# Weight loads, PV, V evacuation and expert output re-ordered in an eight-core attention and expert kernel

### What is the reference?

```python
# per core; x is (2048, 2048)
xn = layernorm(x)
q, k, v = (einsum('sd,hed->hse', xn, W) for W in (W_Q, W_K, W_V))    # 16 heads of 128
p  = softmax(where(causal, -1e9, einsum('hse,hme->hsm', q, k) / sqrt(128)))
x  = x + einsum('hse,hde->sd', einsum('hsm,hme->hse', p, v), W_O)
g  = layernorm(x)
logits = g @ Wr.T + br                                             # 8 experts
h  = einsum('nd,erd->ner', g, A)                                   # rank 64
y  = einsum('ner,eor->neo', h, B) / 64
x  = x + y[argmax(logits)] * max(softmax(logits))
```

### What does the change do?

1. V's pair 0 weights and head 0's first Q and K weights and head 1's K weights are loaded with one transfer each instead of eight and four, and x's tiles from 2 on are issued only when the V weights have landed. 2. In steps of a big tile whose only unit is a V unit, ScalarE evacuates V ahead of the exponentials. 3. The PV products of the big pairs 7, 6, 5 and 4 come one step later in heads 0 to 13. 4. In slot 14 head 15's first four K and Q units come first, then V's tiles 8 to 14; tile 15 moves to slot 15. The first two groups of output weights and the first residual tile are loaded in slot 14, the others are spread over slot 15, and the expert weights come at its end. 5. The expert output y of a tile is computed one tile later: `hmT` has two buffers, and three groups of the next tile's output projection come before `experts_in` and the fourth behind it.

```diff
--- before.py
+++ after.py
@@ -25,7 +25,7 @@
 
 ORDER_A = (15, 1, 14, 0, 13, 3, 12, 2, 11, 5, 10, 4, 9, 7, 8, 6)
 ORDER_B = (7, 6, 8, 5, 9, 4, 10, 3, 11, 2, 12, 1, 13, 0, 14, 15)
-PV_A = {7: 5, 0: 7, 6: 9, 1: 11, 5: 13, 2: 15, 4: 17, 3: 19}
+PV_A = {7: 6, 0: 7, 6: 10, 1: 11, 5: 14, 2: 15, 4: 18, 3: 19}
 PV_B = {3: 4, 4: 7, 2: 8, 5: 11, 1: 12, 6: 15, 0: 16, 7: 18}
 LATE = (14, 15)
 QK_SEQ = {0: ((0, 0), (1, 0), (0, 1), (1, 1), (0, 2), (1, 2), (0, 3), (1, 3)),
@@ -100,13 +100,16 @@
 def units_at(h, k):
     units = []
     if h == 15:
-        if k in (0, 1, 4, 6):
-            units.append(("qk", 15, {0: 4, 1: 5, 4: 6, 6: 7}[k]))
+        if k in (0, 1, 5, 7):
+            units.append(("qk", 15, {0: 4, 1: 5, 5: 6, 7: 7}[k]))
+        elif k == 2:
+            units.append(("v", 7, 15))
     elif h == 14:
-        if k < 8:
-            units.append(("v", 7, 8 + k))
-        elif k % 2 == 0:
-            units.append(("qk", 15, k // 2 - 4))
+        tiles = {4: 8, 5: 9, 6: 10, 8: 11, 10: 12, 12: 13, 14: 14}
+        if k < 4:
+            units.append(("qk", 15, k))
+        elif k in tiles:
+            units.append(("v", 7, tiles[k]))
     else:
         if h == 13 and k % 2 == 0:
             units.append(("v", 7, k // 2))
@@ -241,7 +244,7 @@
         wqk = put("wqk", [128, 3, DC, 128], BF16, at_w)
         wvp = put("wvp", [128, DC, 256], BF16, at_w + 12 * KB)
         hm = put("hm", [128, NE, RK], BF16, at_w)
-        hmT = put("hmT", [128, 4, 128], BF16, at_w + 1 * KB)
+        hmT = put("hmT", [128, 2, 4, 128], BF16, at_w + 1 * KB)
         faT = put("faT", [128, DC, ER], BF16, at_w + 4 * KB)
         qT = [put(f"qT{i}", [128, S], BF16, at_qkv[i]) for i in range(2)]
         kT = [put(f"kT{i}", [128, S], BF16, at_qkv[i] + 4 * KB) for i in range(2)]
@@ -329,7 +332,7 @@
             def v_unit(pair, tile):
                 b = claim(("v", pair, tile))
                 if tile == 0:
-                    pe.wait_ge(wv_ld, 128 * (pair + 1))
+                    pe.wait_ge(wv_ld, 16 + 128 * pair)
                 j, c = tile // 4, (tile % 4) * 128
                 for dc in range(DC):
                     mm = pe.matmul(acc[b][:, 0:256], xnT[:, j, dc, c:c+128], wvp[:, dc, :],
@@ -341,7 +344,7 @@
                 b = claim(("qk", head, idx))
                 mat, j = qk_seq(head)[idx]
                 n = 2 * head + mat
-                pe.wait_ge(wqk_ld[n % 3], 64 * (n // 3 + 1))
+                pe.wait_ge(wqk_ld[n % 3], 16 + 64 * (n // 3))
                 for dc in range(DC):
                     mm = pe.matmul(acc[b][:, 0:512], wqk[:, n % 3, dc, :], xnT[:, j, dc, :],
                                    start=(dc == 0), stop=(dc == DC-1))
@@ -436,7 +439,7 @@
                     if i:
                         pe.wait_ge(y_ev, 4 * i + dmc - 3)
                     for q in range(4):
-                        mm = pe.matmul(y_bank[dmc], hmT[:, q, :], fbB[:, q, dmc*512:(dmc+1)*512],
+                        mm = pe.matmul(y_bank[dmc], hmT[:, i % 2, q, :], fbB[:, q, dmc*512:(dmc+1)*512],
                                        start=(q == 0), stop=(q == 3))
                     mm.then_inc(y_mm, 1)
 
@@ -477,13 +480,16 @@
                 if more:
                     out_proj(i + 1, 0)
                     out_proj(i + 1, 1)
+                    out_proj(i + 1, 2)
                 experts_in(i)
                 if more:
-                    out_proj(i + 1, 2)
+                    out_proj(i + 1, 3)
+                elif i:
+                    experts_out(i - 1)
                 experts_turn(i)
-                if more:
-                    out_proj(i + 1, 3)
-                experts_out(i)
+                if more and i:
+                    experts_out(i - 1)
+            experts_out(NT - 1)
 
         @block.vector
         def _(dve):
@@ -591,9 +597,9 @@
 
             def ht_evac(t):
                 dve.wait_ge(ht_mm, t + 1)
-                if t:
-                    dve.wait_ge(y_mm, 4 * t)
-                dve.tensor_copy(hmT[:], sc[2][:, 512:768].bitcast(BF16).rearrange(
+                if t >= 2:
+                    dve.wait_ge(y_mm, 4 * t - 4)
+                dve.tensor_copy(hmT[:, t % 2], sc[2][:, 512:768].bitcast(BF16).rearrange(
                     "p (c e) -> p c e", c=4)).then_inc(ht_ev, 1)
 
             def y_evac(t, dmc):
@@ -619,22 +625,23 @@
             for t in range(NT):
                 more = t + 1 < NT
                 if more:
-                    o_evac(t + 1, 0)
-                    g_stats(t + 1, 0)
-                    o_evac(t + 1, 1)
-                    g_stats(t + 1, 1)
+                    for dmc in range(3):
+                        o_evac(t + 1, dmc)
+                        g_stats(t + 1, dmc)
                 route(t)
                 h_evac(t)
-                if more:
-                    o_evac(t + 1, 2)
-                    g_stats(t + 1, 2)
-                ht_evac(t)
                 if more:
                     o_evac(t + 1, 3)
                     g_stats(t + 1, 3)
                     g_moments(t + 1)
-                for dmc in range(4):
-                    y_evac(t, dmc)
+                    ht_evac(t)
+                if t:
+                    for dmc in range(4):
+                        y_evac(t - 1, dmc)
+                if not more:
+                    ht_evac(t)
+            for dmc in range(4):
+                y_evac(NT - 1, dmc)
 
         @block.scalar
         def _(act):
@@ -699,12 +706,16 @@
             qk_evac(0, 6)
             qk_evac(0, 7)
             for seq in range(256):
+                units = units_at(seq // 16, seq % 16)
+                early = tile_at(seq) >= 8 and len(units) == 1 and units[0][0] == "v"
+                if early:
+                    v_evac(units[0][1], units[0][2])
                 exps(seq)
-                for u in units_at(seq // 16, seq % 16):
-                    if u[0] == "v":
+                for u in units:
+                    if u[0] == "qk":
+                        qk_evac(u[1], u[2])
+                    elif not early:
                         v_evac(u[1], u[2])
-                    else:
-                        qk_evac(u[1], u[2])
                 if seq in PV_AT:
                     z_evac(PV_AT[seq])
             z_evac(126)
@@ -749,6 +760,10 @@
                 pool.dma_start(out=wqk[:, n % 3, 4*q:4*q+4].rearrange("p c e -> p (c e)"),
                                in_=src[n // 2, :, 512*q:512*q+512]).then_inc(wqk_ld[n % 3], 16)
 
+            def load_first(n):
+                src = wq_d if n % 2 else wk_d
+                pool.dma_start(out=wqk[:, n].rearrange("p c e -> p (c e)"), in_=src[n // 2]).then_inc(wqk_ld[n], 16)
+
             def load_v(pair, q):
                 if pair and q == 0:
                     pool.wait_ge(v_mm, 16 * pair)
@@ -792,8 +807,7 @@
             pool.wait_ge(c_idb, 1)
             pool.affine_select(idb[:], ones[:], [[1, 128]], ALU.is_equal, 0.0,
                                base=0, channel_multiplier=-1).then_inc(c_idb, 1)
-            for q in range(8):
-                load_v(0, q)
+            pool.dma_start(out=wvp[:].rearrange("p c e -> p (c e)"), in_=wv_d[0]).then_inc(wv_ld, 16)
             for e in range(NE):
                 pool.memset(desc[:, e:e+1], float(NE - e))
             pool.memset(maskU[:], 0.0).then_inc(c_mask, 1)
@@ -802,13 +816,11 @@
                                base=0, channel_multiplier=1).then_inc(c_mask, 1)
             ln_scale(0)
             ln_scale(1)
-            for q in range(4):
-                load_qk(0, q)
-                load_qk(1, q)
+            load_first(0)
+            load_first(1)
             ln_scale(2)
             ln_scale(3)
-            for q in range(4):
-                load_qk(2, q)
+            load_first(2)
             pool.dma_start(out=wrT[:].rearrange("p c e -> p (c e)"), in_=wr_d).then_inc(wr_ld, 16)
             for t in range(4, NT):
                 ln_scale(t)
@@ -843,29 +855,28 @@
                             cast_wo(casts)
                             casts += 1
             pool.wait_ge(wo_cast, 16 * 64)
+            for k in range(2, 16):
+                at_step(14, k)
+                if k < 6:
+                    load_wo(0, k - 2)
+                elif k < 10:
+                    load_wo(1, k - 6)
+                elif k == 10:
+                    pool.wait_ge(pv_mm, 8 * 14)
+                elif k < 15:
+                    xt_load(0, k - 11)
+            pool.wait_ge(s_mm, 15 * CHUNKS)
             pool.wait_ge(v_mm, 128)
-            for k in range(11, 16):
-                at_step(14, k)
-                if k < 15:
-                    load_wo(0, k - 11)
-                else:
-                    load_wo(1, 0)
-            pool.wait_ge(pv_mm, 8 * 14)
-            pool.wait_ge(s_mm, 15 * CHUNKS)
-            for k in range(16):
+            for k in range(3, 16):
                 at_step(15, k)
-                if k < 3:
-                    load_wo(1, k + 1)
```

(29 more changed lines are left out.)

### What did one profiled run look like?

How to read it: one execution, slowest core, us unless ns; L and a number is a source line. 1 busy time by engine, 2 the same in 40 slices (tenths; PEclk the granted TensorE clock), 3 DMA queues, 4 the chain that set the end, 5 groups by cost and what they waited for, 6 DMA issues and landing times.

```text
span 1563.8 us, 25754 instructions; the slowest of 8 cores (1539.4 to 1563.8 us)
## 1 busy us (share of the span) xinstructions
PE 1326.8 (85%) x8256; PEld 762.5 (49%) x8256; DVE 760.5 (49%) x1600; ACT 568.6 (36%) x1217; POOL 258.4 (17%) x523
## 2 busy tenths in 40 slices
PE   0898998989899999898998989997338999999995
PEld 0664554555565555456555545663114444444442
DVE  3655445546444654554554465564414434444442
ACT  1444445545444544544554455554301101011010
POOL 4113111111111111111111111001122222222111
PEclk9999999999899999999999999998669999999998
DMA  9709969969777986976996888649994343343432
GB/s 268 204 28 127 104 81 124 105 80 118 95 101 90 119 115 78 124 97 87 113 115 95 102 129 113 98 89 168 197 151 118 93 135 102 101 135 86 117 81 68
DMA packets 373282, 177.91 MB, mean 114 GB/s; under 512 B 327072, under 2 KB 359840, under 8 KB 371104
## 3 DMA queue, kind: packets, MB, share of 16 engines
q1 hardware_dynamic: 322448, 96.51, 38.9%
q0 software_dynamic: 50704, 79.75, 30.2%
HBM read 117.51 MB, written 25.17 MB: 91 GB/s over the span
## 4 chain that ended last, share of the span: by engine, by line
PE 48%; DMA 22%; DVE 10%; issue 10%; ACT 6%; POOL 2%; SPq 1%; DVEq 0%; ACTq 0%; POOLq 0%
PE acc L346 17%; DMA pT<-pbig 13%; PE sc L401 8%; PE acc L383 7%; PE acc L335 6%; DMA gT<-gb 6%; PE sc L419 4%; PE sc L366 4%; DVE negm L525 4%; DMA wvp<-wv 3%; ACT pbig L677 3%; ACT gb L685 2%; DVE pbig L544 1%; DVE nmx L519 1%; DVE bst L501 1%
## 5 line engine op out<-in xcount | busy, mean ns | idle before, releaser
L346 PE MATMUL acc<-xnT,wqk 128*128 128x512 bf16 x2048 | 465.1, 380 | 31.0 <-ACT vs L650 30.5
L525 DVE TENSOR_REDUCE negm<-sc 128x1 f32<-128x1024 f32 (+7 forms) x256 | 241.8, 986 | 307.3 <-PE sc L366 254.8
L677 ACT ACTIVATE pbig<-sc,nmx 128x1024 bf16<-128x1024 f32 (+7 forms) x256 | 235.2, 923 | 296.9 <-DVE nmx L528 296.9
L346 PEld LDWEIGHTS acc<-xnT,wqk 128*128 128x128 bf16 x2048 | 195.3, 98 | 257.2 <-issue 42.8
L335 PE MATMUL acc<-wvp,xnT 128*128 128x256 bf16 x2048 | 251.5, 278 | 34.9 <-DMA wvp<-wv 33.0
L335 PEld LDWEIGHTS acc<-wvp,xnT 128*128 128x128 bf16 x2048 | 197.9, 100 | 68.3 <-issue 40.3
L401 PE MATMUL sc<-woT,zT 128*128 128x512 bf16 x1024 | 229.3, 380 | 0.0
L383 PE MATMUL acc<-pT,vs 128*128 128x256 bf16 x1024 | 139.4, 281 | 89.7 <-DMA pT<-pbig 88.8
L366 PE MATMUL sc<-kT,qT 128*128 128x512 bf16 (+3 forms) x640 | 162.3, 356 | 13.8 <-ACT pbig L677 11.1
L383 PEld LDWEIGHTS acc<-pT,vs 128*128 128x128 bf16 x1024 | 100.4, 100 | 135.5 <-issue 105.3
L401 PEld LDWEIGHTS sc<-woT,zT 128*128 128x128 bf16 x1024 | 99.6, 98 | 117.2 <-issue 0.8
(11 more groups left out here) (69 smaller groups left out, 1063.7 us busy)
## 6 DMA issues: line engine op xcount, KB each, us to landing
xst<-x SPq DMA_DIRECT2D x16, 1024.0 KB, 8.4
xt<-x POOLq DMA_DIRECT2D x64, 256.0 KB, 4.1
out<-xt POOLq DMA_DIRECT2D x64, 256.0 KB, 2.9
wvp<-wv POOLq DMA_DIRECT2D x64, 128.0 KB, 4.5
wqk<-wk POOLq DMA_DIRECT2D x64, 128.0 KB, 3.9
wqk<-wq POOLq DMA_DIRECT2D x64, 128.0 KB, 4.6
wob<-wo POOLq DMA_DIRECT2D x64, 128.0 KB, 4.4
woT<-wob POOLq DMA_DIRECT2D x16, 512.0 KB, 6.4
```

Of the source, the lines that this page charges most:

```text
L346: mm = pe.matmul(acc[b][:, 0:512], wqk[:, n % 3, dc, :], xnT[:, j, dc, :], start=(dc == 0), stop=(dc == DC-1))
L525: then_own(dve.tensor_reduce(negm[:, r, c:c+1], sc[n % 3][:, 0:min(1024, keys - 1024 * c)], axis=AX.X, op=ALU.max, negate=True))
L677: act.activation(p_rows(seq)[:, 1024*c:1024*c+w], sc[n % 3][:, 0:w], AF.Exp, bias=nmx[:, seq % 4:seq % 4 + 1], accum_out=sums[:, seq % 4, ...
```

### How fast was the old version?

| | us |
|---|---|
| runs of the kernel before | 1565.37 median, 1558.01 to 1574.04 |
| the profiled execution | 1565.36, span 1563.8 on its slowest core |
| cores' spans | 1539.4 to 1563.8, mean granted clock 0.961 to 0.970 |
| TensorE matmul busy | 1326.8 (85% of the span) |
| VectorE, ScalarE, GpSimd busy | 760.5, 568.6, 258.4 |
| first scores of head 0 start | 121.5 |
| chain that ended last | PE 48%, DMA 22%, DVE 10%, issue 10%, ACT 6% |

### Faster or slower?

The edit saved 6.3% of the run time.

The changed kernel took 1468.91 us (median, 1465.05 to 1489.90) against 1567.98 us of the kernel before on the same chip: ratio 0.9366, 95% interval 0.9295 to 0.9437, faster by 6.3%. The profiled execution has a span of 1463.7 us on its slowest core, 1455.9 to 1463.7 us over the cores, mean granted clock 0.963 to 0.966.

A forecast was written before the change was run, and what follows sets the result against it. TensorE was taken to bound the kernel, with a list of waits above its work; 17 + 22 + 22 + 13 + 22 = 96 us removed, less some 6 us for waits coming back, gave 1475 us, range 1445 to 1515.

The forecast's parts named there:

- Heads 0 to 13: Middle heads: waits for V's evacuation go, 22 us; big pairs' waits for transposed probabilities nearly all covered, 22 us.
- The opening: Start to first scores: V products start some 20 us earlier, then x sets the pace; 17 us gained.
- The last two heads: Four waits of 48.2 us behind weight transfers: about 3 MB move a slot earlier, expert weights stay last; 13 us gained.
- strongest way to the other side: Last heads' transposes starve, tighter heads meet full transfer queues, every removed wait returns for pT: 1585 us; slower given 0.02.
- The experts: Expert stage: y a tile later adds an output projection in between; all gT waits but first and last go, 22 us.

### Why was the prediction right, and where its terms were wrong?

The forecast was 1475 us, 93 us under the measured time of before (1568 us); the measured time was 1469 us, 99 us under it. The direction, the bound (TensorE, plus a list of waits to be removed) and the total held. The total held because errors of both signs cancelled: no term of it was within a fifth of what was measured.

**The main cause.** V's evacuation ahead of the big exponentials. With that edit alone put back, the changed kernel's ratio to the kernel before rose from 0.9366 to 0.9771, about 64 of the 99 us, and heads 0 to 13 went from 760.6 back to 830.7 us. TensorE used two PSUM banks in turn, and the unit that wanted V's bank waited until ScalarE had passed two exponentials of 1.1 us and their wait for the row maximum. ScalarE was only 36% busy: the order of its work held TensorE up, not its load.

**Heads 0 to 13: forecast 44 us, measured 73.** I gave 22 us each to V early (V's evacuation ahead of the exponentials) and to PV later (the PV product of a big pair one step later, against its wait for pT, the transposed probabilities). By the traces heads 0 to 13 took 833.9 us with neither edit, 830.7 with PV later alone, 776.8 with V early alone and 760.6 with both. In the time of the whole kernel PV later is not clear of the noise: with it alone put back the ratio was 0.9428 against 0.9366, and the intervals overlap. Three things were mis-sized:
- The clock. A wait of TensorE can cost more than itself. Busy time of the same matmuls fell by 14.7 us here, and 11.9 us of it is the clock, which stood at 0.50 for 23.8 us before and never after; over single head periods its mean was down to 0.92. My sum had waits alone.
- The waits for V's weights (11.1 us), which I left standing, fell to 1.1 us; with the PV steps put back alone they were 10.2 us.
- I summed the edits as if they were independent. The PV of a big pair moved into the very steps that have a V unit. Without the early evacuation the pT waits fell (35.6 to 3.0 us) and the V waits rose (30.5 to 51.2 us); that the one comes from the other is read from the order in the step. Only together do both vanish. I also feared that the earlier pace would lengthen the transposes and that the later exponentials would cost 8 us; neither showed: the pT waits of big tiles fell to 3.1 us, and the transfers were busy 0.81 in both, at 104 and then 114 GB/s.

**The opening: forecast 17 us, measured 8.** I let x's arrival set the pace, 76 us for all of it and 25 us of tail. The first part held: the transfers' busy share was 0.73 from 70 to 75 us and 0.01 from 75 to 80. The tail did not: the first scores came at 113.7 us (121.5 before), some 38 us after x was in. The pace is that of the loop of statistics, normalization, transposes and V and K, Q units, 4.8 us a tile. From the transposes of the sixth tile (index 5),

```profile
57.86 1.06 PE L450 MATMUL sc<-idb,xnb 128*128 128x128 bf16 x16
```

```profile
50.12 1.05 PE L453 MATMUL sc<-idb,xnb 128*128 128x128 bf16 x16 [1.78 <-ACT xnb L652]
```

to the first scores both kernels take 63.6 us (121.5 - 57.9 and 113.7 - 50.1). The start of V some 16 us earlier (25.59 instead of 41.25) gave the loop a lead of only 7.7 us, because by the trace the held tiles of x then arrived late; the chain of waits of the changed kernel has, in place of 35.26 us for V's weights,

```profile
2.00 15.70 DMA wvp<-wv
...
19.09 23.53 DMA xst<-x
```

The Trainium skill, "DMA: Bandwidth & Descriptors", section "Queues, rings and completion order", says that each transfer engine turns from queue to queue packet by packet; by that, the weights on GpSimd's queue take their share from x on SyncE's. The trace agrees as far as it goes: from 18 to 44 us x took 58.8% of the engines' time and the weights 33.9%.

**The last two heads: forecast 13 us gained, measured 12 us lost.** This step failed in sign: the waits for pT in these heads, of which I had taken 13 us off, stayed at 50.6 and 50.5 us. I counted only which loads left the end of slot 15 and not what they do in slot 14. That slot had waits for transposed probabilities already (8.6 us), and got eight loads of output weights and four of x where it had five of weights: it took 70.3 us instead of 58.5, waits 15.8 us, clock 0.83 instead of 0.91. With these loads alone put back at their old steps, and the new order of units kept, slot 14 took 58.1 us and the whole kernel 0.9232 of before instead of 0.9366, some 21 us less. By the traces 12 us of this are slot 14, 10 us are the last stage (350.0 instead of 360.0 us), which are not shown to come from the loads, and slot 15 took 5 us back. My strongest way to the other side, 1585 us, was that the weights pulled into slot 14 starve the probability transposes of both last heads; that came true in slot 14 alone, for 12 us.

**The experts: forecast 22 us, measured 29.** The mechanism was right: one more output projection of 3.45 us between the layernorm and the products that need gT, the transposed rows, covers the wait, and only the first and last are left (14.5 of 36.7 us, so 22.2 us of waits went, as forecast). Of the other 7 us, 5.9 are busy time of the same matmuls, and this is the clock again: behind six of the 16 waits the next 16 matmuls took 4.9 to 5.3 us, behind the other ten 3.61 us. With y, the expert output, alone put back into its own tile, this stage took 406.0 us instead of 360.0, and the kernel 2.4% more, so beside the moved loads the edit is worth more than the 29 us.

The Trainium skill, "TensorE: Matmul & The Clock Gate", section "HAM oscillation — how this bites in real kernels", tells of a kernel whose repeated waits for transfers made each following burst start at the slow clock. These traces agree in part: the slow clock came behind six of the 16 waits (5.28 against 3.61 us behind one of 2.00 us), and not behind each.

Not settled: why the pT waits also fell, from 35.6 to 20.6 us, when V came early and the PV steps did not move; and how the gain of the opening divides between the held x and the whole weight loads, which was not tried apart.

### What carries over to other kernels?

When two engines hand PSUM banks to each other, look at what the evacuating engine does just before the evacuation: a short copy placed in a wait that this engine has anyway can be worth more than its row in the list of waits, here 64 us (57 us without the later PV) for a row of 30.5 us. Beside a removed wait of TensorE price the matmuls that follow it at the lower clock, which in the expert stage was the case behind six waits of 16, and price edits that put work into the same step together. A load moved out of a crowded stage must be charged where it lands: ask whether that stage has waits of its own on the transfers.

### What did the runs show of the hardware?

The granted clock fell after some waits of TensorE of about 2 us and not after others, and the length of the wait does not tell which. In the expert stage of the kernel before, one wait per tile, the 16 matmuls of 512 columns took 5.3, 5.28, 5.3, 5.05 and 5.3 us behind waits of 1.64, 2.00, 1.77, 2.46 and 1.89 us, and 3.61 us behind waits of 2.10 and 3.09 us. The mean clock was 0.98 over 300 us there, and 1.00 over 280 us without a wait. In heads 0 to 13 it never fell behind the 24 waits for V's evacuation (1.6 us at most), and did beside waits of 2.1 to 3.2 us. After the long waits of slot 15 it was at the lower level: the 13 PV matmuls behind a wait of 24.8 us took 2.93 us, and 13 in the middle of the heads, with no wait before them, took 1.58 us.
